# Sources of a deformable convolution: transposed per band from copied windows, or once per image through a DRAM scratch

### What does this kernel compute?

```python
x = x + _L0_conv_ref(_gn(x), ...)     # its result is x1
x = x + _L1_conv_ref(_gn(x), ...)
...
# in _L1_conv_ref: b images, c = 128 channels, h = w = 56, K = 9 taps
offset = lax.conv_general_dilated(x, offset_w, (1, 1), ((1, 1), (1, 1)), ...) + offset_b
py, px = base_y + off[:, :, 0], base_x + off[:, :, 1]     # where each tap reads
samp = corner(y0, x0, (1 - ty) * (1 - tx)) + corner(y0, x0 + 1, (1 - ty) * tx) \
     + corner(y0 + 1, x0, ty * (1 - tx)) + corner(y0 + 1, x0 + 1, ty * tx)
out = jnp.einsum('bkhwc,ock->bohw', samp, weight)
...   # group norm over 32 groups, scale, shift, relu
```

### What was edited?

The normalised image x1 is transposed once per image instead of once per window. Its rows are padded to 60 pixels. Ten groups (two halves of rows, five column remainders), each of four transposes, take pixels 20 apart, so that 84 pixels land on the partitions; the group is moved from PSUM by ScalarE (image 0) or VectorE (image 1) and stored to a DRAM scratch, which is ordered by column remainder. The sources of a band are loaded from there by eleven transfers, one for each column of the window, each of 11 x 10 x 128 values: 5,120 bytes in one piece for each of 11 partitions. `gT` is now double (`gT_0`, `gT_1`); the second one and the stored groups lie over tensors that are no longer in use. GpSimd's copies and the waits that belonged to them are gone; GpSimd clears the borders of image 1's padded x1. The transposes of image 0 are put beside its offsets, those of image 1 beside steps 7 and 8. PSUM banks 6 and 7, where free, join the ring of banks for samples. The queue of SyncE takes the transfers of the offsets between those of the sources.

```diff
-WIN_AT = (4, 7, TAPS)
-WINDOWS_AT = (0, 3, 6)
+PIXW = 60
+PIX_ROWS = HW // 2
+PIX_RUN = PIXW // TSTEP
+PIX_STEP = TSTEP * WIN_TILES
+PIX_SRC = PIX_ROWS * PIXW // PIX_STEP
+PIX_GROUPS = HW // PIX_ROWS * TSTEP
...
@@ work_order
+        if BESIDE_OFF <= u < BESIDE_OFF + PIX_GROUPS:
+            out += [("pixels", 0, u - BESIDE_OFF)]
...
+    for k in range(PIX_GROUPS):
+        at(done + 3 + (k + 7) // TAPS, (k + 7) % TAPS, ("pixels", 1, k))
...
@@ bank_uses
-        return 6 + i % 2 if s < CHUNKS - EARLY else 6
+        return 6 + i % 2
...
-        free = CHUNKS - EARLY <= step < CHUNKS - EARLY + 3 or step > CHUNKS - EARLY + 6
-        banks = (4, 5, 7) if free and use[0] == "sample" else (4, 5)
+        done = CHUNKS - EARLY
+        banks = (4, 5)
+        if use[0] == "sample":
+            banks += (6,) if done <= step < done + 3 or step > done + 4 else ()
+            banks += (7,) if done <= step < done + 3 or step > done + 6 else ()
...
+        elif stage == "pixels":
+            take((stage, *at), 6)
...
@@ SyncE
+            def store_pixels(n):
+
+                for k in range(PIX_GROUPS):
+                    sp.wait_ge(pix_read.sem, pix_read.value(n, k + 1))
+                    half, m = divmod(k, TSTEP)
+                    first, size = half * PIX_ROWS * PIX_RUN, PIX_ROWS * PIX_RUN
+                    sp.dma_start(dram["pixels"][n, m, first:first + size, :].rearrange("(p u) c -> p u c", u=WIN_TILES),
+                                 pixels(n, k)).then_inc(pix_stored.sem, 16)
+
+            def load_sources(g):
+
+                d, s = divmod(g, TILES)
+                if s == 0:
+                    sp.wait_ge(pix_stored.sem, pix_stored.value(d + 1, 0))
+
+                if g >= 2:
+                    sp.wait_ge(slot_mm.sem, SLOT["sample", g - 2, last_piece(band_of(g - 2), TILES - 1)] + 1)
+                y = TSTEP * ORDER[s]
+                for wx in range(WIN):
+                    q, m = divmod(1 + wx, TSTEP)
+                    columns_m = dram["pixels"][d, m].rearrange("(h q) c -> h q c", q=PIX_RUN)
+                    sp.dma_start(gT_of[g % 2][wx:SRC:WIN, :, :], columns_m[y:y + WIN, q:q + TILES, :]
+                                 ).then_inc(sources_in[g % 2].sem, 16)
...
-            for n in range(IMAGES):
-                load_coords(n)
-                move_offsets(n, parts_of[n], R_of[n])
+            load_coords(0)
+            store_pixels(0)
+            move_offsets(0, 0, parts_of[0], R_of[0])
+            load_sources(0)
+            move_offsets(0, 1, parts_of[0], R_of[0])
+            for g in range(1, BANDS):
+                if g == CHUNKS - EARLY + 5:
+                    move_offsets(1, 0, parts_of[1], R_of[1], (1,))
+                load_sources(g)
+                if g == CHUNKS - EARLY + 4:
+                    load_coords(1)
+                    store_pixels(1)
+                elif g == CHUNKS - EARLY + 5:
+                    move_offsets(1, 0, parts_of[1], R_of[1], (0, 2, 3))
+                elif g == CHUNKS - EARLY + 6:
+                    move_offsets(1, 1, parts_of[1], R_of[1])
...
@@ GpSimd
-            def windows(g, k):
...
@@ ScalarE
+            def read_pixels(n, k):
+
+                act.wait_ge(pix_mm.sem, pix_mm.value(n, k + 1))
+                nc.scalar.activation(pixels(n, k), bank[BANKS["pixels", n, k][0][0]][0:PIX_SRC, :].rearrange(
+                    "p (u c) -> p u c", c=C), ACT.Copy).then_inc(pix_read.sem, 1)
...
@@ VectorE
-            def sources(g, k):
...
@@ TensorE
-                pe.wait_ge(win_read.sem, WIN_GROUPS * i + j // WIN_TILES + 1)
-                mm(bank[BANKS["sample", i, k][0][0]][:, 0:nt * SIZE[b] * SIZE[j]], gT[:, j, :],
+                if k == 0:
+                    pe.wait_ge(sources_in[i % 2].sem, sources_in[i % 2].value(i // 2 + 1, 0))
+                mm(bank[BANKS["sample", i, k][0][0]][:, 0:nt * SIZE[b] * SIZE[j]], gT_of[i % 2][:, j, :],
...
-            def transposes(g, k):
...
+            def pixels_first(n, k):
+                bank_free("pixels", n, k)
+                if k == 0:
+                    pe.wait_ge(xp1_ready.sem, xp1_ready.value(n + 1, 0))
+                    if n:
+                        pe.wait_ge(borders_set.sem, 4)
+                place = bank[BANKS["pixels", n, k][0][0]]
+                half, m = divmod(k, TSTEP)
+                rows = xp1_of[n].rearrange("p h w -> p (h w)")
+                for u in range(WIN_TILES):
+                    at = (1 + PIX_ROWS * half) * PIXW + m + TSTEP * u
+                    last = nc.tensor.transpose(place[0:PIX_SRC, C * u:C * (u + 1)],
+                                               rows[:, at:at + PIX_STEP * (PIX_SRC - 1) + 1:PIX_STEP], ident[:])
+                last.then_inc(pix_mm.sem, 1)
```

More of the change, by code:

```diff
@@ L69 @@
 WIN_TILES = 4
-WIN_GROUPS = -(-TILES // WIN_TILES)
 SLOW_GROUPS = SLOW_CHUNKS // WIN_TILES
+PIXW = 60
[4 more added lines that the diff above has]
+PIX_GROUPS = HW // PIX_ROWS * TSTEP
+PIX_FIRST = 6
 assert START[-2] + SIZE[-2] == START[-1]
@@ L110 @@
 STATS_AT = 1
-WIN_AT = (4, 7, TAPS)
-def window_read_at(g):
-    return WIN_AT if g < CHUNKS - EARLY else (5, 8, TAPS)
-WINDOWS_AT = (0, 3, 6)
 def new_chunks():
@@ L421, in bank_uses @@
                     taken[b] = len(places)
-            if step < BANDS and t in WIN_AT:
-                take(("sources", step * WIN_GROUPS + WIN_AT.index(t)), side(step))
     return places
@@ L453, in build @@
         pair_avg = sb("pair_avg", [C, C])
-        gsel = sb("gsel_sb", [C, C])
         ones = sb("ones_sb", [C, C])
[L456 to L461, removed]
+        with ExitStack() as part_b:
+            ke_w = sb("ke_w_sb", [STAGED, QUARTERS, COLS, QUARTER], scope=part_b)
+            c1_w = sb("c1_w_sb", [C, C], scope=part_b)
+            em1_w = sb("em1_w_sb", [C, 2, C], scope=part_b)
+            em2_w = sb("em2_w_sb", [C, TAPS * KGROUPS], scope=part_b)
+            em2_hi = sb("em2_hi", [C, TAPS * KGROUPS], F32R, scope=part_b)
+            em2_lo = sb("em2_lo", [C, TAPS * KGROUPS], F32R, scope=part_b)
+            gsel = sb("gsel_sb", [C, C], scope=part_b)
+        gT_1 = sb("gT_1", [SRC, TILES, C])
+        part_b_end = sb("part_b_end", [C, 48])
         last_tap = slice(0, KGROUPS)
@@ L483, in build @@
         d_im = sb("d_im", [C, PIX])
-        xp = sb("xp", [C, PADW, PADW])
+        xp_wide = sb("xp", [C, PADW * PIXW])
         vp = sb("vp", [C, PADW, PADW])
-        xp1 = sb("xp1", [C, PADW, PADW])
+        xp1 = sb("xp1", [C, PADW, PIXW])
+        xp = xp_wide[:, 0:PADW * PADW].rearrange("p (h w) -> p h w", w=PADW)
+        xp1_1 = xp_wide[:, :].rearrange("p (h w) -> p h w", w=PIXW)
         rounds = len(OFF_ROUNDS)
@@ L522, in build, with pixels @@
         R_0 = sb("R_0", [OFFK, PIX], BF16)
-        gT = sb("gT", [SRC, TILES, C])
-        win = sb("win", [C, 2, WIN_TILES * SRC])
+        gT_0 = sb("gT_0", [SRC, TILES, C])
+        gT_of = gT_0, gT_1
+        pixels_0 = sampled[0:PIX_SRC, 0:PIX_GROUPS * WIN_TILES * C].rearrange("p (k u c) -> p k u c", k=PIX_GROUPS, c=C)
+        pixels_1 = vp[:].rearrange("p h w -> p (h w)")[0:PIX_SRC, 0:PIX_FIRST * WIN_TILES * C].rearrange(
+            "p (k u c) -> p k u c", k=PIX_FIRST, c=C)
+        pixels_last = k_im[0:PIX_SRC, PIX - (PIX_GROUPS - PIX_FIRST) * WIN_TILES * C:PIX].rearrange(
+            "p (k u c) -> p k u c", k=PIX_GROUPS - PIX_FIRST, c=C)
+        def pixels(n, k):
+            return pixels_0[:, k] if n == 0 else pixels_1[:, k] if k < PIX_FIRST else pixels_last[:, k - PIX_FIRST]
+        win = xp_wide[:, 0:2 * WIN_TILES * SRC].rearrange("p (b q) -> p b q", b=2)
         x_of = x_0, x_1
@@ L533, in build @@
         prod_of = xp1, xp
-        xp1_of = xp1, xp
+        xp1_of = xp1[:, :, :], xp1_1
         d_of = d_im[:], vp[:].rearrange("p h w -> p (h w)")[:, 0:PIX]
@@ L553, in build @@
         slow_g = S[0:SLOW_SRC, 0:SLOW_CHUNKS * C].rearrange("p (u c) -> p u c", c=C)
-        slow_S = gT[0:SLOW_SRC].rearrange("p j c -> p (j c)")[:, 0:2 * CPX].rearrange("p (a q) -> p a q", a=2)
+        slow_S = gT_0[0:SLOW_SRC].rearrange("p j c -> p (j c)")[:, 0:2 * CPX].rearrange("p (a q) -> p a q", a=2)
         pair = [ctx.enter_context(nc.psum_tensor(f"pair{i}", [C, 2, 512], F32)) for i in range(4)]
@@ L642, in build @@
         s_ready = sem("s_ready")
-        win_copied = sem("win_copied")
-        win_mm = sem("win_mm")
-        win_read = sem("win_read")
+        borders_set = sem("borders_set")
+        pix_mm = sem("pix_mm", PIX_GROUPS)
+        pix_read = sem("pix_read", PIX_GROUPS)
+        pix_stored = sem("pix_stored", 16 * PIX_GROUPS)
+        sources_in = [sem(f"sources_in_{i}", 16 * WIN) for i in range(2)]
         slot_mm = sem("slot_mm")
@@ L703, in s_tap @@
             return s_of(q // TAPS)[:, q % TAPS].rearrange("p r w -> p (r w)")
-        def group(k):
-            return range(WIN_TILES * k, min(WIN_TILES * (k + 1), TILES))
         def samples_of(i):
@@ L726, in build @@
```

(41 more changed lines are left out.)

### What did one profiled run look like?

One profiled execution on the slowest core, in us unless ns is written; L12 is line 12 of the kernel. 1 busy time (PEld: TensorE's weight loads), 2 busy tenths in 40 slices (PEclk: granted clock), 3 DMA queues, 4 the chain that ended last, 5 costly groups with the idle time before them and its releaser, 6 DMA issues.

```text
span 557.0 us, 7787 instructions; the slowest of 8 cores (552.3 to 557.0 us)
## 1 busy us (share of the span) xinstructions
PE 484.9 (87%) x2444; PEld 304.4 (55%) x2444; DVE 352.9 (63%) x800; ACT 352.3 (63%) x823; POOL 177.8 (32%) x393
## 2 busy tenths in 40 slices
PE   0399989999766996899999889999998999999980
PEld 0344335555432444676676665545776667877660
DVE  3502376888985689876767985534566666666414
ACT  1255543234113117999888986757898999999633
POOL 1000004576512276755233633212221443222000
PEclk9999999999867998999999999999999999999995
DMA  7767625231000000000000000000000002000003
GB/s 184 203 144 166 152 58 117 49 87 56 9 0 3 1 15 10 2 1 2 0 2 1 1 0 5 6 10 8 5 0 2 0 2 115 2 1 0 2 1 120
DMA packets 10406, 21.45 MB, mean 39 GB/s; under 512 B 3189, under 2 KB 5257, under 8 KB 10232
## 3 DMA queue, kind: packets, MB, share of 16 engines
q1 hardware_dynamic: 10360, 20.89, 14.4%
HBM read 5.27 MB, written 3.21 MB: 15 GB/s over the span
## 4 chain that ended last, share of the span: by engine, by line
PE 54%; ACT 17%; DVE 14%; issue 8%; SPq 3%; DMA 2%; POOL 1%; ACTq 0%; POOLq 0%; DVEq 0%
PE pair L1713 10%; PE pair L1724 9%; PE pair L1752 6%; ACT pair L1065 6%; PE pair L1633 6%; PE pair L1697 5%; PE pair L1670 4%; ACT S L1069 3%; ACT sampled L1043 3%; PE pair L1671 3%; PE pair L1735 3%; DVE xp L1307 2%; DVE S L1437 2%; PE pair L1648 2%; PE pair L1649 1%
## 5 line engine op out<-in xcount | busy, mean ns | idle before, releaser
L1065 ACT ACTIVATE pair<-pair 121x560 f32<-121x560 f32 (+1 forms) x180 | 125.0, 694 | 28.6 <-PE pair L1752 28.0
L1713 PE MATMUL pair<-S,gT 121*128 121x225 f32 (+3 forms) x416 | 131.6, 400 | 1.8 <-ACT sampled L1043 1.0
L1437 DVE SCALAR_TENSOR_TENSOR S<-pair,S 121x280 f32<-121x280 f32 (+1 forms) x180 | 86.7, 482 | 72.4 <-ACT S L1069 70.8
L1724 PE MATMUL pair<-sampled,def_w 128*128 128x280 f32 (+2 forms) x378 | 123.3, 414 | 0.9 <-ACT sampled L1043 0.9
L1043 ACT ACTIVATE sampled<-pair 128x225 f32<-128x225 f32 (+2 forms) x208 | 84.7, 408 | 14.7 <-PE pair L1713 13.6
L1307 DVE SCALAR_TENSOR_TENSOR xp<-pair,gw,vp 128x448 f32<-128x448 f32 x119 | 77.9, 678 | 18.1 <-PE pair L1671 17.4
L1069 ACT ACTIVATE S<-pair 121x280 f32<-121x280 f32 (+1 forms) x180 | 79.8, 443 | 0.1
L1724 PEld LDWEIGHTS pair<-sampled,def_w 128*128 128x128 f32 x378 | 69.3, 189 | 15.5 <-ACT sampled L1043 2.1
L1713 PEld LDWEIGHTS pair<-S,gT 121*128 121x128 f32 x416 | 67.8, 190 | 16.6 <-ACT sampled L1043 6.6
L871 POOL TENSOR_TENSOR y_im<-y_im,xp 128x448 f32<-128x448 f32 x40 | 43.0, 1076 | 47.1 <-DVE xp L1313 43.2
L871 POOL TENSOR_TENSOR xp<-xp 128x448 f32<-128x448 f32 x40 | 43.7, 1092 | 35.2 <-DVE xp L1313 31.7
(11 more groups left out here) (165 smaller groups left out, 647.0 us busy)
## 6 DMA issues: line engine op xcount, KB each, us to landing
stage<-xp SPq DMA_DIRECT2D x48, 130.2 KB, 2.4
stage<-xp SPq DMA_DIRECT2D x72, 72.2 KB, 2.1
x<-in_x SPq DMA_DIRECT2D x2, 896.0 KB, 7.5
out<-d_im SPq DMA_DIRECT2D x1, 1568.0 KB, 5.2
x<-in_x SPq DMA_DIRECT2D x2, 672.0 KB, 9.2
out<-vp SPq DMA_DIRECT2D x3, 448.0 KB, 3.6
def_w<-in_def_w SPq DMA_DIRECT2D x1, 576.0 KB
sel<-in_sel SPq DMA_DIRECT2D x1, 429.6 KB
```

The lines of the kernel that those rows point to most:

```text
L1065: nc.scalar.activation(both, both, ACT.Abs).then_inc(ax_ready.sem, 1)
L1437: nc.vector.scalar_tensor_tensor(to, bank[2 * (q % 2) + 1][0:SRC, 0:columns(q // TAPS)], -1.0, to, ALU.add, ALU.mult).then_inc(p_ready.sem, 1)
L1713: mm(bank[BANKS["sample", i, k][0][0]][:, 0:nt * SIZE[b] * SIZE[j]], gT[:, j, :], s_of(i)[:, t0:t0 + nt, :, START[j]:START[j] + SIZE[j]], ...
L1724: last = mm(bank[BANKS["conv", i, p][0][0]][:, 0:n], def_w[:, t, :], samples_of(i)[:, t, at:at + n], start=t == 0, stop=t == TAPS - 1)
```

### What were the times without the change?

| | |
|---|---|
| time, median of 3 runs | 557.95 us (557.2 to 559.07) |
| time of the profiled execution | 558.88 us |
| its span, slowest core (the 8 cores) | 557.0 us (552.3 to 557.0) |
| TensorE busy | 484.9 us (87%) |
| VectorE busy | 352.9 us (63%) |
| ScalarE busy | 352.3 us (63%) |
| GpSimd busy | 177.8 us (32%) |
| transposes of windows (TensorE) | 200 |
| evictions of sources (VectorE) | 60, 35.7 us |
| copies of windows (GpSimd) | 200, 52.1 us |

### Faster or slower?

New time over old: 0.987, so faster.

The changed kernel takes 551.23 us (median of 4 runs, lowest 551.08) against 558.0 us before (median of 4 runs): a ratio of 0.987, with a 95% interval of 0.985 to 0.989, or about 7 us less.

What follows compares the result with a forecast made beforehand. TensorE was taken to set the pace nearly everywhere, with ScalarE full in the early bands and taking over from 400 us; 6.5 - 1.5 - 5 - 5.5 = -5.5 us gave about 552 us, range 544 to 559.5.

Steps and rivals of the forecast that it cites:

- Image 0's 40 transposes: Beside image 0's offsets, before the bands, where TensorE is full: the added transposes cost about 6.5 us.
- the 0.163 us per transpose: TensorE busy time per transpose in the late bands, 9.6 us for 59; used to price transposes removed and added.
- Steps up to 260 us: Early bands, where ScalarE is full (10.00 of 10 us): a gain of only 1 to 2 us.
- Five bands from 260 to 340 us: These bands lose 8 us of TensorE work, of which 5 us were counted as gain.
- Steps with image 1's transposes: Four bands from 340 to 400 us: removed and added TensorE work cancel, net zero.
- the two terms that cancel: From 340 to 400 us: 6.5 us of TensorE work removed, 6.5 us put back by image 1's 40 transposes.
- The late bands: Eight bands from 400 us on lose 13 us of TensorE work; ScalarE takes over, so 5 to 6 us gained.
- ScalarE's room: From 400 us on: ScalarE waited for TensorE only 6.6 us in 120 us, so 5 to 6 us counted.
- VectorE and GpSimd have room, so their work is free to remove: VectorE loses 60 evictions and keeps 10, GpSimd's 200 copies go; both have room, and no gain was counted.
- The loads of sources cost nobody a wait: In the bands: sources are loaded a band ahead, and nobody was expected to wait for them.

### Why was the prediction right in its total and off in its parts?

The prediction was 552 us and the kernel took 551.23 us. The main cause of the gain is TensorE time freed in the bands: with ten unread transposes per band put back into the changed kernel (and its ring of PSUM banks as before), the last ten bands took 133.7 us instead of 127.3 us with the old ring alone, and the kernel 561.46 us instead of about 552.2 us. The other way round, the kernel before with 126 of its 200 transposes left out, and every copy and eviction kept, took 549.36 us instead of 558 us. This mechanism is the one that was foreseen. That the total came so close is luck, because errors of both signs met.

The bands run in 20 steps, numbered from 0. In the kernel before, step 0 starts with VectorE's first product at about 213 us, step 3 at 259 us, step 8 at 341 us, step 11 at 400 us, and the last product comes at 521 us. Times of steps are medians over cores.

- **Image 0's 40 transposes, foreseen at +6.5 us before the bands.** The place was right, the size too large. The first product of the bands comes 3.6 us later on the four cores that were read and 4.0 us later in the median of all eight, in a stage whose end differed by almost 4 us between the cores before. With 27 of the 40 left out of the changed kernel it came 2.5 to 2.9 us earlier, 0.09 to 0.11 us for each. The step that failed is the 0.163 us per transpose, taken from busy time: inside a group one more transpose holds the next matmul off by only 0.11 us.
- **Steps up to 260 us, foreseen at -1 to -2 us.** Wrong in sign: steps 0 and 1 take 1.25 us more on four cores and 0.5 us more in the median of all eight, and step 2 takes 0.2 us more. The prediction looked only at ScalarE's load. TensorE, which waits for others here, lost the transposes that had filled its waits, and its granted clock fell to 0.51 at 230 to 235 us on core 4 (1.00 before). With unread transposes back in the bands, that stretch was at 1.00, and the two steps took 27.1 to 27.3 us on every core instead of 27.7 to 29.2 us without them.
- **Five bands from 260 to 340 us, foreseen at -5 us.** Steps 3 to 7, which fill this stretch, gained 4.45 us, all of it in steps 3 to 6. The size was right, the attribution not: the unread transposes gave back only 1.8 us of it, and shortening VectorE's evictions in the kernel before, with GpSimd's copies left out, gained 1.5 us of the same steps. No run assigns the remaining 1.1 us or so.
- **Steps with image 1's transposes, foreseen at zero.** Steps 7 to 9 took 0.5 us more, close to what was foreseen, but the two terms that cancel were each put at 6.5 us and are much smaller. The 30 unread transposes put back there cost 2.1 us. With 27 of the 40 new ones left out the steps took 60.6 instead of 62.8 us, which is about 3.3 us for all 40 (an estimate from those two times). The wider ring of PSUM banks gives back 1.0 us there.
- **The late bands, foreseen at -5 to -6 us with ScalarE as the new limit.** ScalarE did become the limit: over the last ten bands it was busy 125.25 of 135.70 us before and 122.85 of 126.60 us after. But these bands gained 9.1 us, and 7.7 us of that lie behind 400 us, in nine bands where the prediction counted eight. The mis-sized term is ScalarE's room, which was read as its waits for TensorE: 6.6 us in the 120 us that were read, 9.3 us in the whole ten bands. The gain exceeds what came out of these waits, which fell to 3.1 us; ScalarE's idle time fell by 6.7 us in all, and the other 2.4 us came out of its busy time, because its instructions overlap more when they follow each other closely. The 9.1 us are, by the runs, 6.4 us of transposes, 0.7 us of the PSUM bank that joins the ring, and 2.0 us of what else went. Of these 2.0 us, 1.5 us are the shortening of VectorE's evictions and 0.2 us GpSimd's copies; that the rest is what the shortened evictions still cost is likely and not shown.
- **"VectorE and GpSimd have room, so their work is free to remove".** Wrong for VectorE. The kernel before with its evictions cut from 597 to 286 ns and no copies took 554.69 us; with the copies alone gone it took 557.34 us, no difference to the kernel before (ratio 0.9992, 0.998 to 1.0004). VectorE is busy only 88 of 136 us in these bands, yet its evictions cost time. How they act is not shown. One way would be that an eviction in front of a product delays TensorE's next pair of matmuls, but TensorE's weight loads waited for products 15.9 us with the full evictions and 16.0 us with the short ones. The other way fits better: the weight loads of the transposes waited for an eviction to free their bank, 2.9 us before, 2.4 us without the copies and 1.2 us with the short evictions (core 4, last ten bands).
- **The loads of sources cost nobody a wait, as foreseen.** The 220 transfers of 55 KB take the DMA share of the late bands from 0.04 to 0.20, and TensorE's waits in these bands name no transfer.

One passage of the Trainium skill bears on the price that was mis-sized: the page "TensorE: Matmul & The Clock Gate", section "Part 4: PE-mode transpose", gives about 275 ns for a transpose inside a kernel, most of it latency. This trace agrees on the duration: 272 ns in the median. That number is not the price: here one transpose cost 0.06 us in the late bands, where ScalarE takes over part of the time, and about 0.1 us beside the offsets.

### What carries over to other kernels?

Price an instruction by what its removal moves, start to start, and not by its duration or its share of busy time: 272 ns of duration were 163 ns of busy time and 64 to about 110 ns on the path. The waits of the engine that takes over are no exact bound either: ScalarE's were 9.3 us in the last ten bands, and 9.1 us were gained there with 3.1 us of waits left. An engine with room (VectorE, 65% busy) can still cost time if another engine waits for one of its instructions; so look at who waits for the work that will go, and at its share of busy time second. And before work is taken away from an engine that waits for others, look at its clock in that stretch.

### What was not expected of the hardware?

- Leaving work out made matmuls slower: in the changed kernel, after TensorE of core 4 had been busy 3.24 of 5 us, the granted clock was 0.51 in the 5 us that followed. Steps 0 and 1 took 0.5 us more in the median of the eight cores, and 1.8 us more on the two cores where the clock fell last. The changed kernel with unread transposes in between, and the old ring, had 1.00 there.
- The steps of the bands repeat between cores to 0.1 us in most cases, while the start of the bands varies by almost 4 us (209.9 to 213.6 us in the kernel before). The half-clock stretches before the bands lie differently on each core: at 170 to 175 us the granted clock before was 1.00 on three cores and between 0.63 and 0.89 on the other five; at 175 to 180 us it was between 0.50 and 0.67 on all eight.
- ScalarE's instructions overlap in the trace, and more so when they stand close together: the same 312 took 125.25 us of busy time in 135.70 us and 122.85 us in 126.60 us.
